# A two-layer graph network on 8 cores: gates laid out channel-major, low parts moved from GpSimd to VectorE, the residual transposed at the end

## The edit

- Gates are computed channel-major: the weights are the stationary operand, 512 nodes the moving one, so all of a gate's matmuls have 512 columns and the bias is a per-partition value that ScalarE's activation adds. A half graph is one block of 8 fills (hid, r, in, z, each for 2 channel halves) in two PSUM banks, spread over the 8 steps by `AT_STEP`.
- The update is `x + n + (x - n)(1 + tanh)/2` on 128x512 and 128x1024 tiles; the result is transposed back by TensorE (8 transposes for a block), and the layer norm's statistics are read from PSUM; ScalarE writes the normalised tiles.
- `Alo` and the low part of the convolved values go from GpSimd to VectorE. GpSimd keeps the power -0.5, once for a block.
- The relu and shift of the convolved values: the shift goes into `set_y`, the relu into the high part (ScalarE) and the low part (a `max` in the subtraction); `relu_y` is gone.
- `x1` is neither stored nor loaded; biases are loaded as 128x6 columns and no longer as 128x768 rows.
- The last half graph has its z in two groups of 256 columns (`last_z`), and its layer norm in two pairs of tiles.

The diff, cut to its core (removed functions of the gates stand in the kernel above):

```diff
                     sp.dma_start(odd[:, i, 0:TAPS // 2, :], t["conv2_w"][:, i, 1::2, :]).then_inc(wl, 16)
                 nodes_early, nodes_late = nodes_sync(sp)
                 nodes_early()
-                for bs, ks, ready in UNITS:
-                    sp.wait_ge(x1r, ready)
-                    for b in bs:
-                        at = slice(ks[0], ks[-1] + 1)
-                        sp.dma_start(t["x1"][b][:, at, :], x1[:, b, at, :]).then_inc(x_st, 16)
-                sp.wait_ge(x_st, X1_STORES)
                 nodes_late()
             @block.gpsimd
...
                 def set_y(co, b):
-                    nc.vector.tensor_tensor(y[:, co, b, :], xhi[:, b, co, :].bitcast(F32), xlo[:, b, co, :].bitcast(F32),
-                                            ALU.add).then_inc(yi, 1)
+                    nc.vector.scalar_tensor_tensor(y[:, co, b, :], xhi[:, b, co, :].bitcast(F32), shift[:, 1, co:co + 1],
+                                                   xlo[:, b, co, :].bitcast(F32), ALU.add, ALU.add).then_inc(yi, 1)
...
                             ALU.mult, ALU.add)
                     ins.then_inc(ya, 1)
-                def relu_y(b, co):
-                    v.wait_ge(ya, 2 * DC)
-                    v.wait_ge(sr, OPS_TO[NS - 1])
-                    nc.vector.tensor_scalar(y[:, co, b, :], y[:, co, b, :], shift[:, 1, co:co + 1], 0.0,
-                                            ALU.add, ALU.max).then_inc(yr, 1)
                 def last_sums(n):
                     if n < 4:
                         sums(NS - 1, slice(n, n + 1))
-                    if n in (4, 5):
-                        relu_y(0, n - 4)
-                    if n == 9:
-                        for co in range(DC):
-                            relu_y(1, co)
                 v.wait_ge(gl, 16)
...
     FIRST_GATE = range(NM, NM + DC)
...
+    NF = len(FILL)
+    COLS = {"r": 0, "z": D, "hid": 2 * D, "in": 2 * D}
+    NBLK = 2 * B
+    AT_STEP = ((0, 1), (2,), (3,), (4,), (5,), (6,), (), (7,))
+    LAST = NBLK - 1
+    HB = H2 // 2
+    def out_bank(g, k):
+        return pD[0][:, 0:D] if (g, k) == (LAST, BT - 1) else pP[k // 2][:, k % 2 * D:(k % 2 + 1) * D]
+    def block_at(b, n):
+        g = 2 * b - 1 + n // NT
+        return g if g >= 0 else None
+    def half_of(g):
+        b, h = divmod(g, 2)
+        return b, h, slice(h * H2, (h + 1) * H2)
...
-        def split_c(b, h):
-            pool.wait_ge(ch_r, 2 * b + h + 1)
-            at = slice(h * H2, (h + 1) * H2)
-            nc.gpsimd.tensor_tensor(f.ylo[:, :, b, at], y[:, :, b, at], chi[:, h].bitcast(F32), ALU.subtract).then_inc(cl_r, 1)
-        def low_A(b, n):
-            pool.wait_ge(ah_r, STEPS * b + n + 1)
-            a = n % 3
-            nc.gpsimd.tensor_tensor(Alo[:, a], E[:, n % 4], Ahi[:, a].bitcast(F32),
-                                    ALU.subtract).then_inc(alo_r, 1)
-        def rstd_of(g_b, g_k):
-            pool.wait_ge(g_v, NT * g_b + g_k + 1)
-            nc.gpsimd.tensor_tensor(rstd[:, :], veps[:, :], half[:, 0:1], ALU.pow).then_inc(g_p, 1)
+        def rstd_of(g, half_block=0, at=slice(0, BT)):
+            pool.wait_ge(g_v, g + half_block + 1)
+            nc.gpsimd.tensor_tensor(rstd[:, at], veps[:, at], half[:, at], ALU.pow).then_inc(g_p, 1)
         def body(b):
-            gates, nxt = b > 0, b + 1 < B
             for n in range(STEPS):
-                p = n // 2
-                low_A(b, n)
-                if n in (7, 11):
-                    split_c(b, n // 11)
-                if n % 2 == 1 and has_gates(gates, p - 1):
-                    rstd_of(*gate_tile(b, p, 1))
+                if n % NT == 5 and not first(b):
+                    rstd_of(block_at(b, n) - 1)
...
         def hi_c(b, h):
-            act.wait_ge(f.y_ready, DC * (b + 1))
+            act.wait_ge(f.y_added, 2 * DC)
+            act.wait_ge(f.y_summed, f.Y_SUMS)
             if first(b):
                 act.wait_ge(wo, NM + DC)
             else:
-                act.wait_ge(gn_m, 2 * (NT * (b - 1) + NT // 2 * (h + 1)))
-            nc.scalar.copy(chi[:, h], y[:, :, b, h * H2:(h + 1) * H2]).then_inc(ch_r, 1)
+                act.wait_ge(g_m, NF * (2 * (b - 1) + h + 1))
+            nc.scalar.activation(chi[:, h], y[:, :, b, h * H2:(h + 1) * H2], ACT.Relu).then_inc(ch_r, 1)
...
-        def tanh_rz(g_b, g_k):
-            g = NT * g_b + g_k
-            act.wait_ge(rz_r, g + 1)
-            if not (first(g_b) and g_k == 0):
-                act.wait_ge(new_r, g)
-            nc.scalar.activation(th[:, :], rz[:, :], ACT.Tanh, scale=0.5).then_inc(th_r, 1)
-        def tanh_n(g_b, g_k):
-            g = NT * g_b + g_k
-            act.wait_ge(na_r, g + 1)
-            if not (first(g_b) and g_k == 0):
-                act.wait_ge(g_f, g)
-            nc.scalar.activation(nn[:, :], n_arg[:, :], ACT.Tanh).then_inc(n_r, 1)
+        def halve_hidden(g, c):
+            act.wait_ge(g_m, NF * g + c + 1)
+            if first(g) and c == 0:
+                act.wait_ge(bs, 2)
+            if g:
+                act.wait_ge(t_r, 2 * g)
+            nc.scalar.activation(hid[:, c, :], pG[c][:, :], ACT.Identity, scale=0.5, bias=hid_bias[:, c:c + 1]).then_inc(hid_r, 1)
+        def tanh_r(g, c):
+            act.wait_ge(g_m, NF * g + 2 + c + 1)
+            if g:
+                act.wait_ge(u_r, g)
+            nc.scalar.activation(rn[:, c, :], pG[c][:, :], ACT.Tanh, scale=0.5, bias=rz_bias[:, c:c + 1]).then_inc(r_r, 1)
+        def tanh_n(g, c):
+            act.wait_ge(na_r, 2 * g + c + 1)
+            nc.scalar.activation(rn[:, c, :], rn[:, c, :], ACT.Tanh, bias=gbias[:, 0, 2 * DC + c:2 * DC + c + 1]).then_inc(n_r, 1)
+        def tanh_z(g, c):
+            act.wait_ge(g_m, NF * g + 6 + c + 1)
+            if g:
+                act.wait_ge(v_r, 2 * (g - 1) + c + 1)
+            nc.scalar.activation(zz[c][:, :], pG[c][:, :], ACT.Tanh, scale=0.5, bias=rz_bias[:, DC + c:DC + c + 1]).then_inc(z_r, 1)
+        def tanh_last_z(part, c):
+            act.wait_ge(g_m, NF * LAST + 6 + 2 * part + c + 1)
+            if part == 0:
+                act.wait_ge(v_r, 2 * (LAST - 1) + c + 1)
+            cols = slice(part * HB, (part + 1) * HB)
+            nc.scalar.activation(zz[c][:, cols], (pN, pG)[part][c][:, 0:HB], ACT.Tanh, scale=0.5,
+                                 bias=rz_bias[:, DC + c:DC + c + 1]).then_inc(z_r, 1)
+        gate_part = {"hid": halve_hidden, "r": tanh_r, "in": tanh_n, "z": tanh_z}
+        def norm(g, half_block=0, tiles=range(BT)):
+            act.wait_ge(g_o, g + half_block + 1)
+            if g:
+                act.wait_ge(o_st, 16 * 2 * g)
+            for k in tiles:
+                nc.scalar.activation(outt[:, k, :], out_bank(g, k), ACT.Identity,
+                                     scale=rstd[:, k:k + 1], bias=offset[:, k:k + 1]).then_inc(o_r, 1)
...
         def body(b):
-            gates, nxt = b > 0, b + 1 < B
+            nxt = b + 1 < B
             for n in range(STEPS):
-                p = n // 2
+                g = block_at(b, n)
                 if n + 3 < STEPS:
                     exps(b, n + 3)
...
                         exps(b + 1, 1)
                         hi_msg(b + 1, 0)
                         hi_A(b + 1, 0)
-                if has_gates(gates, p):
-                    (tanh_n if n % 2 else tanh_rz)(*gate_tile(b, p))
+                if g is not None:
+                    for i in AT_STEP[n % NT]:
+                        kind, c = FILL[i]
+                        gate_part[kind](g, c)
+                if n % NT == 6 and not first(b):
+                    norm(g - 1)
             if nxt:
                 hi_msg(b + 1, 1)
...
         def late():
             for b in range(B):
                 body(b)
-            for k in range(4, NT):
-                tanh_rz(B - 1, k)
-                tanh_n(B - 1, k)
+            for i, (kind, c) in enumerate(FILL[:6]):
+                gate_part[kind](LAST, c)
+                if i == 4:
+                    norm(LAST - 1)
+            for c in range(DC):
+                tanh_last_z(0, c)
+            tanh_last_z(1, 0)
+            norm(LAST, 0, range(2))
+            tanh_last_z(1, 1)
+            norm(LAST, 1, range(2, 3))
...
+        def low_A(b, n):
+            v.wait_ge(ah_r, STEPS * b + n + 1)
+            a = n % 3
+            nc.vector.tensor_tensor(Alo[:, a], E[:, n % 4], Ahi[:, a].bitcast(F32),
+                                    ALU.subtract).then_inc(alo_r, 1)
+        def split_c(b, h):
+            v.wait_ge(ch_r, 2 * b + h + 1)
+            at = slice(h * H2, (h + 1) * H2)
+            nc.vector.scalar_tensor_tensor(f.ylo[:, :, b, at], y[:, :, b, at], 0.0, chi[:, h].bitcast(F32),
+                                           ALU.max, ALU.subtract).then_inc(cl_r, 1)
...
+        def sum_x(g):
+            b, _h, sl = half_of(g)
+            if g:
...
+            nc.vector.tensor_tensor(xu[:, :, :], xhi[:, b, :, sl].bitcast(F32), xlo[:, b, :, sl].bitcast(F32),
```

(261 more changed lines are left out.)

190 lines of the change are left out of this document (63 added, 127 removed).

## The program it belongs to

```python
h = relu(bn1(conv1d(x, conv1_w)))                 # one tap
h = bn2(conv1d(h, conv2_w, pad=8))                # 17 taps
x_conv = relu(h + x)
s = x @ w_se.T + b_se                             # 3 values per node
A = exp(-dist(s, s)) * adj                        # 1024 x 1024 per graph
msg = relu(x @ w_msg.T + b_msg)
x_nmp = A @ msg
gi = concat([x_conv, x_nmp]) @ w_ih.T + b_ih      # r, z, n parts of 256
gh = x @ w_hh.T + b_hh
r = sigmoid(gi_r + gh_r);  z = sigmoid(gi_z + gh_z)
n = tanh(gi_n + r * gh_n)
out = layernorm(x + (1 - z) * n + z * x)          # over the 256 channels
```

## Baseline

| | |
|---|---|
| median of 3 runs | 396.06 us (393.57 to 396.22) |
| profiled execution, its own time | 394.25 us |
| its span, slowest core | 392.5 us (cores 386.6 to 392.5) |
| PE busy | 343.4 us, 88% |
| DVE busy | 312.6 us, 80% |
| ACT busy | 141.7 us, 36% |
| POOL busy | 78.9 us, 20% |
| granted clock of the cores | 0.946 to 0.963 |

### Profiler output for the unedited kernel

The page is one execution under the profiler, slowest core; times in us unless marked ns, Lnnn a source line. Parts: engine busy times, 40 slices in busy tenths (PEclk is TensorE's granted clock), DMA queues, the critical chain, the costliest instruction groups (busy, mean ns, idle before and its releaser), DMA issues.

```text
span 392.5 us, 4517 instructions; the slowest of 8 cores (386.6 to 392.5 us)
## 1 busy us (share of the span) xinstructions
PE 343.4 (88%) x1565; PEld 258.3 (66%) x1565; DVE 312.6 (80%) x512; ACT 141.7 (36%) x241; POOL 78.9 (20%) x84
## 2 busy tenths in 40 slices
PE   3999866949998958949999789999999989999993
PEld 1455665838886646618875467678777767778882
DVE  2328567998989989899999967778877787786885
ACT  1457835263321133240266613323343323422111
POOL 1112000000000000000045634131223353430242
PEclk9999968998999997968999989999999999999997
DMA  7999960000000000003546321110322221001110
GB/s 205 264 314 301 297 147 2 0 0 2 27 0 2 0 1 0 0 2 94 179 147 194 107 80 35 50 55 6 112 73 80 82 63 60 27 27 39 40 43 27
DMA packets 19535, 31.24 MB, mean 80 GB/s; under 512 B 2200, under 2 KB 11864, under 8 KB 19512
## 3 DMA queue, kind: packets, MB, share of 16 engines
q1 hardware_dynamic: 19224, 30.88, 26.7%
q10 hardware_dynamic: 288, 0.08, 0.1%
HBM read 26.76 MB, written 4.19 MB: 79 GB/s over the span
## 4 chain that ended last, share of the span: by engine, by line
DVE 39%; PE 35%; issue 13%; ACT 6%; DMA 3%; SPq 1%; POOL 1%; DVEq 0%; POOLq 0%; ACTq 0%
PE f_pY L83 20%; PE f_pT L83 5%; DVE Dlo L603 4%; DMA w<-in_l_w 3%; PE f_pH L83 3%; PE f_pY L917 2%; ACT E L1326 2%; ACT whi L382 2%; DVE E L1470 2%; DVE res L1511 2%; DVE wlo L630 2%; DVE outt L1526 2%; DVE y L688 2%; PE f_pT L1600 1%; DVE rz L1484 1%
## 5 line engine op out<-in xcount | busy, mean ns | idle before, releaser
L83 PE MATMUL f_pY<-Dhi,whi 128*128 128x512 f32 x140 | 59.0, 421 | 16.9 <-DVE wlo L627 7.5
L83 PE MATMUL f_pY<-Dlo,whi 128*128 128x512 f32 x140 | 57.6, 411 | 0.0
L83 PE MATMUL f_pY<-Dhi,wlo 128*128 128x512 f32 x140 | 57.3, 409 | 0.0
L1258 POOL TENSOR_TENSOR Alo<-E,Ahi 128x512 fp32r<-128x512 f32 x32 | 44.3, 1389 | 59.2 <-ACT Ahi L1337 59.2
L83 PEld LDWEIGHTS f_pY<-Dhi,whi 128*128 128x128 f32 x140 | 28.0, 200 | 27.1 <-DVE wlo L627 8.8
L1470 DVE TENSOR_TENSOR E<-E,adj 128x512 f32<-128x512 f32 x32 | 29.7, 931 | 20.0 <-ACT E L1326 19.9
L447 ACT CAST Dhi<-Dt 128x1036 fp32r<-128x1036 f32 x18 | 18.3, 1057 | 51.8 <-DVE Dt L659 21.9
L83 PEld LDWEIGHTS f_pY<-Dlo,whi 128*128 128x128 f32 x140 | 28.1, 201 | 6.4
L83 PEld LDWEIGHTS f_pY<-Dhi,wlo 128*128 128x128 f32 x140 | 27.8, 199 | 6.9
L1361 ACT ACTIVATE th<-rz 128x512 f32<-128x512 f32 x16 | 10.1, 633 | 58.7 <-DVE rz L1484 58.7
L83 PE MATMUL f_pY<-Ahi,msgh 128*128 128x512 f32 x64 | 26.5, 414 | 1.7 <-POOL Alo L1258 1.7
(11 more groups left out here) (233 smaller groups left out, 846.1 us busy)
## 6 DMA issues: line engine op xcount, KB each, us to landing
adj<-in_adjT SPq DMA_DIRECT2D x32, 256.0 KB, 2.9
w<-in_l_w SPq DMA_DIRECT2D x10, 512.0 KB, 12.2
even<-in_conv_w SPq DMA_DIRECT2D x2, 1152.0 KB, 19.4
x<-in_x SPq DMA_DIRECT2D x4, 512.0 KB, 18.4
odd<-in_conv_w SPq DMA_DIRECT2D x2, 1024.0 KB, 20.8
n_x<-x_scratch SPq DMA_DIRECT2D x16, 128.0 KB, 2.7
out<-outt SPq DMA_DIRECT2D x16, 128.0 KB, 1.9
wstg<-in_w_ih SPq DMA_DIRECT2D x4, 384.0 KB, 4.3
```

What stands on the lines that cost most here:

```text
L83: last = nc.tensor.matmul(out, a, b, start=start and k == 0, stop=stop and k == len(steps) - 1)
L1258: nc.gpsimd.tensor_tensor(Alo[:, a], E[:, n % 4], Ahi[:, a].bitcast(F32), ALU.subtract).then_inc(alo_r, 1)
```

## Measured

Slower: a run takes 1.8% more time than it did.

The changed kernel takes 402.23 us (median; 401.89 to 404.17) against 396.09 us before: 1.8% slower, ratio 1.0181 with an interval of 1.0141 to 1.0222.

The account below looks back on a forecast made before the run. VectorE was taken to bound the first gather steps and TensorE the kernel from about 232 us; -3.0 - 1.0 + 3.3 - 2.5 + 4.7 = +1.5 us gave 397.5 us, 8 in 10 between 389.5 and 402.5.

Parts of the forecast that it names:

- What bounds it: VectorE bounds the first eight gather steps (15.0 of 15.0 us busy); TensorE is full from about 232 to 385.6 us.
- First steps: First eight gather steps: shorter masks, no relu or wide bias addition, against added low parts on VectorE; -3 us in all.
- Full stretch: Where TensorE is full: 512-column matmuls -1 us, 24 transposes +3.3 us, fewer stalls on low parts and banks -2.5 us.
- Tail: After TensorE's end: two rounds of statistics, power and norm follow one another, about 4.7 us longer.
- The other side: VectorE keeps ahead in the first steps, TensorE loses none of some 8 us idle, tail costs only 2 us: 389 us.

## Review

### Why the prediction was wrong in size, and the changed kernel is 1.8% slower

The kernel went from 396.09 to 402.23 us, +6.1 us; the forecast was 397.5 us, +1.5 us. The sign of the forecast was right and the range, up to 402.5 us, just held the outcome, but the forecast was 0.4% slower and the outcome is 1.8%; faster by over 1% and slower by over 1% had been given the same chance, 0.27.

**Main cause.** Two places where an engine's queue, which is worked off in order, holds back a short operation that TensorE, or the end, waits for. (1) At the bound between the graphs VectorE makes the first low part of A behind an update, a message tile and two masks; TensorE stands idle 3.4 us and then runs some 9 us at a granted clock of 0.52, its lower level of 1.2 GHz. (2) At the end, the tanh of the last z stands on ScalarE behind the norm of the first pair, and the first pair's transposes stand on TensorE behind the last product: from the last gate matmul to the end 12.4 us instead of 7.1. With only these two orders changed the kernel took 394.84 us, ratio 0.9996 to the kernel before (0.9960 to 1.0031): the slowdown is gone, and a gain, if there is one, is under 0.4%.

**What bounds it.** It was said that TensorE is full after 232 us, so that taking work from VectorE buys little there. That was right: VectorE fell from 312.6 to 276.9 us busy, and with both orders mended the second graph's steps took the time of before for the same gate columns (81.7 us with six gate matmuls, 1.4 us, more, against 80.4). One reading behind it was not: 48 matmuls in 15 us of the first steps were set against 91 in the gate stretch, but many of the 91 have 256 columns. Of 512 columns, at 0.231 us each, 15 us hold 65.

**First steps, forecast -3 us.** It was said that with GpSimd quiet the masks get shorter, and that the relu and a wide bias addition go. From the first gather step to the second graph 75.5 us became 73.0, with the pause of 3.4 us inside; with the pause removed it was 70.0 us, 5.5 us less. 1.4 us of that are six gate matmuls that now stand in the next stretch, and on the cores of before that kept the full clock (74.0 us) the gain for the same columns is 2.6 us. So the size was near, but the way was not the one named: the masks fell from 1.35 to 0.69 us and the first seven steps still took 16.7 us instead of 15.8, since VectorE makes the low parts as well. The gain comes at the eighth step, where TensorE had waited 1.2 and 1.9 us for low parts ahead of the gates and no longer does. With the low parts of A given back to GpSimd and all else kept the first graph's steps took 76.4 us and the kernel 406.33 us: the first seven steps were short again (15.2 us), and a pause of 3.9 us with half clock behind it stood at the eighth. In that run an addition of 4 columns on VectorE took 1.23 us beside GpSimd's subtraction against 0.16 us with GpSimd quiet. The Trainium skill, "SBUF — State Buffer", section "SBUF: two separate sides", says that VectorE and GpSimd share one port pair as "an exclusive lock, not a bandwidth split"; by that rule the small operation waits out the large one, and these two times agree. The low parts on VectorE are not enough alone: put into the kernel before, they gave 0.7 us in this stretch and lost 4.2 us in the next, 399.29 us in all.

**Full stretch, forecast -1.0 + 3.3 - 2.5 = -0.2 us.** This is the step that failed: wider matmuls were to give 1.0 us, 24 transposes to cost 3.3 us, and fewer stalls of TensorE to give 2.5 us. The transposes cost a little less than was said (eight in 0.87 us, so 0.11 us each, 2.6 us for 24). The waits for the low parts of gathered sums and for banks that were to disappear did, but the term took no account of a new one: it was read off the waits of the old order, and the place of the moved subtraction in VectorE's queue at the bound between the graphs was never looked at. The second graph's steps went from 80.43 to 83.85 us and the last gates from 26.55 to 27.86, +4.7 us; less the 1.4 us of the six gate matmuls from the stretch before it is +3.3 us, where -0.2 was forecast. The idle time itself, 3.4 us, falls in the stretch before; behind it comes the clock: 20 matmuls in the 9 us after the pause, 59 in the next 11 us. With the subtraction moved ahead, five of eight cores kept the full clock there and these steps took 81.7 us, and three fell to half clock for 3.4 us and took 83.3; the kernel took 399.15 us. The Trainium skill, "TensorE: Matmul & The Clock Gate", section "What's actually happening", says that the ratio of the gate is set by "how busy the PE has been recently"; the trace agrees, with 1.00 before the pause, 0.52 after it and 1.00 again from 279 us.

**Tail, forecast +4.7 us.** Right: +5.3 us (7.1 to 12.4), and for the reason given, the two rounds that stand one behind the other. With the last tanh and the first pair's transposes put ahead it was 8.2 us, and the kernel took 399.85 us. One group of z instead of two left it at 11.8 us and the kernel at 402.14 us, so as ordered the two groups bring nothing that can be measured.

**The other side.** It was said that with TensorE's idle time in the first steps gone and a tail only 2 us longer the kernel would take 389 us. With both orders mended the tail is 1.1 us longer, and yet the kernel took 394.84 us. The first graph's steps gained 4.2 us for the same columns and not 8: TensorE still waits twice for low parts there, 1.5 us each from matmul to matmul. The second graph's steps gained 0.1 us, since 16 transposes and a new pause of 1.5 us, at a bank that ScalarE frees, took the place of the old waits. The last gates, with 12 transposes in them and a wait of 0.5 us for a bank, took 28.3 us against 26.5.

What stays open: the four stages add up to +7.5 us (medians of the cores), the device time to +6.1. The slowest core decides the metric; its time at half clock differs from run to run, and so do the first 200 us, by up to 8 us from core to core. Which part of the rest is which was not separated.

### What to carry to other kernels

When work moves to another engine, write down where it now stands in that engine's in-order queue at every seam of the program, between iterations and at the end, not only in the steady step: here the waits of the old order went away as planned, and two seams made of an even result one that is 1.8% slower. Count a pause of TensorE of a few microseconds more than once: here the one of 3.4 us was followed by half clock on every core traced, which by an estimate cost 1.2 to 4.2 us more (81.4 to 84.4 us for the second graph's steps, against the 81.7 us without pause and half clock, less the 1.5 us of the new pause in it). And look at clock and matmul count of a stretch, since a busy share of 100% at half clock looks like a full engine.

### What the runs showed of the hardware that was not expected

- An addition of 128x4 on VectorE takes 0.16 us with GpSimd quiet and 1.23 us beside a 128x512 subtraction on GpSimd, on all eight cores: the wait is set by what is left of the other engine's operation and not by the size of one's own.
- The pause of 3.4 us at the bound is followed by half clock on all 24 cores of the three kernels that have it (the changed one and the two that alter its end alone): 3.4 us of it on four, 6.8 us on eight and 10.2 us on twelve, differing from core to core in one execution. With the pause of 1.5 us in its place it is 3.4 us on four cores of 16 and none on twelve.
- Two of the eight cores of the changed kernel's profiled execution show a granted clock between the two levels in the convolution (core 7, the two stretches below), with convolution and first messages at 142 us instead of 139. It is not part of the explanation, since the other six cores lost as much in the stages above, and three of the kernel's four executions took 401.89 to 402.42 us with no core below 0.93 on average.

```profile
150.00:165.00 15.00, 15.00 (x58) 11.02 (x58) 13.87 (x14) 5.12 (x5) 0.95 (x1) 0.81 0.00 0
190.00:204.00 14.00, 14.00 (x66) 11.46 (x65) 11.41 (x16) 6.79 (x11) 0.00 (x0) 0.81 0.40 142
```
